# Loading node parts ahead of stores in one DMA queue, and a longer ring of scatter indices, in a graph-network kernel

## The chip, the cores and the metric

The kernel runs on one core of a Trainium2 chip. The metric is device time in microseconds (us), from the profiler and from timed runs. A core has five engines with in-order instruction streams that synchronise only by semaphores: TensorE (PE), VectorE (DVE), ScalarE (ACT), GpSimd (POOL) and SyncE (SP). SP computes nothing here: it issues DMA transfers into one queue and waits. POOL issues the indirect DMAs (scatter and gather).

## The reference, cut to what matters

Two graph layers over 3125 nodes of 256 features and 50000 edges, each followed by a layer norm. The edges come sorted by `dst`.

```
# layer 0
gathered = edge_weight[:, None] * x[dst]
agg = segment_sum(gathered, src)
x = layernorm(x + relu(agg @ K + bias))
# layer 1
m = relu(concat(x[src], x[dst], edge_attr) @ eW1 + eb1) @ eW2 + eb2
agg = segment_sum(m, dst)
h_upd = relu(concat(x, agg) @ nW1 + nb1) @ nW2 + nb2
h = layer_norm(x + h_upd) * gamma + beta
x = layernorm(x + h)
```

In layer 0 the sum runs over `src`, which is in no order, so that messages are scattered by index into tables in DRAM.

## The kernel before, in words

The 50000 edges are 392 tiles of 128. The nodes are padded to 25 blocks of 128. The work runs in four stages, each a block in which every engine has its own program.

**Stage 1, neighbours.** 188 tiles are treated as dense one-hot products that add into the SBUF tensor `M`. The other 204 tiles are treated in 51 quads of four: DVE builds one-hots and scatter indices, PE forms messages, ACT copies them to SBUF (`messages`, line 684), and POOL adds each tile's 128 message rows by an indirect DMA into one of three tables in DRAM (line 828), 204 scatters in all. DVE's `indices(k)` writes quad k's indices into `idx`, a ring of three quads; from the fourth quad on it first waits until the four scatters of quad k-3, which read that slot, have landed (line 583). The message ring `msg` has three quads too, and ACT waits for the same scatters before it overwrites a slot (line 683). DVE runs a quad ahead of PE and ACT in program order. After the indices of quad k stand on DVE the one-hots of the next quad and the key rows and sums of the dense tiles.

**Stage 2, node parts and heads.** The 25 node blocks are taken in seven parts of 1, 2, 3, 4, 5, 5 and 5 blocks (`parts`). SP's `chunk(c)` loads part c: three table pieces and the piece of `x`, into one of two buffers; from part 2 on it waits on `n_acc` until DVE has summed part c-2, whose buffer it takes. DVE's `sums(c)` (lines 1222 to 1227) waits for the part and adds it up; `offset` and `spread` prepare the normalisation. The order on DVE is sums of part c+1, offset of part c, spread of part c+1. ACT then normalises each block (`norm`, line 1324), PE transposes it (line 1395), and PE multiplies it by two weight halves: the heads A and B (line 1405), in the order of `ab_ops`: A0 A1 A2 A3 B0 A4 A5 B1 A6 A7 B2 and so on, with B11 to B24 at the end. ACT evacuates each head into a ring of six slots (`ring`, line 1335), and SP stores it to DRAM (line 1152). SP's program is one list: loads of parts, loads of edge weights and first edge rows (`edge_weights`, `dst_rows`, `features`), and the 50 stores, each behind a wait on `n_ev` for its evacuation.

**Stage 3, messages of layer 1.** POOL gathers rows of the A table once all A stores have landed; PE, DVE and ACT form and sum the messages of 392 tiles. It starts with rows of the B table.

**Stage 4, update.** Matrix products over all nodes, the norms, and the output.

Of the kernel before, what the change touches and what calls it, by code (L numbers as in the profile page):

```python
# [28 lines left out]
I32 = mybir.dt.int32  # L29
# [4 lines left out]
P = 128  # L34
# [16 lines left out]
def build(nc, a, out, n_nodes, n_tiles):  # L51
# [9 lines left out]
    TA = 4 * QA  # L61
    NGAT = 22
    ND_Q = 2
    NQ = 4
    LEAD = 6

# [30 lines left out]
    ND = 188  # L97
# [17 lines left out]
    table = [nc.dram_tensor(f"table{r}_scratch", (TR, D), F32, kind="Internal").ap() for r in range(TABLES)]  # L115
# [8 lines left out]
    with ctx:  # L124
        def sb(c, name, shape, dt=F32):
            return c.enter_context(nc.sbuf_tensor(name, shape, dt))
# [4 lines left out]
        def sem(name):  # L131
            return ctx.enter_context(nc.semaphore(name))

        def sems(name, n):
            return [sem(f"{name}{i}") for i in range(n)]
# [160 lines left out]
        q_add = sems("q_add", 12)  # L296
# [38 lines left out]
        table_of = [i % 2 for i in range(6)] + [2 - (i - 6) % 3 if TABLES == 3 else i % TABLES for i in range(6, 4 * NQD)]  # L335
        last_of = [max([z for z in range(i) if table_of[z] == table_of[i]], default=-1) for i in range(4 * NQD)]

        def neighbour_fast():
            st = ExitStack()
            with st:  # L340
# [36 lines left out]
                junk = sb(st, "junk_q", [P, 4, P])  # L377
                dup = sb(st, "dup_q", [P, 2, 4])
                jump = sb(st, "jump_q", [P, 2, 4])
                idx = sb(st, "idx_q", [P, 12], I32)  # L380
                pick = sb(st, "pick_q", [P, 2, P])
                msg = sb(st, "msg_q", [P, 12, D])
                sq = sb(st, "sq_d", [P, 4, P])
# [9 lines left out]
                with nc.Block() as block:  # L393
# [57 lines left out]
                    def _(dve):  # L451
# [121 lines left out]

                        def indices(k):

                            r, s, t = k % 2, 4 * (k % 3), ND + 4 * k
                            dve.wait_ge(q_dup, 4 * k + 4)
                            dve.scalar_tensor_tensor(jump[:, r, :], dup[:, r, :], 1.0, spare_c[:, t:t + 4], ALU.min,
                                                     ALU.mult).then_inc(q_jump, 1)
                            dve.wait_ge(q_jump, k + 1)  # L580
                            if k >= 3:
                                for j in range(4):
                                    dve.wait_ge(q_add[s + j], 16 * (k // 3))
                            dve.tensor_tensor(idx[:, s:s + 4], jump[:, r, :], src_c[:, t:t + 4], ALU.add).then_inc(q_idx, 1)

                        def key_rows(t):
# [30 lines left out]
                        for s in range(-4, 4 * NQD + 8):  # L617
                            k, j = s // 4 + 1, s % 4
# [192 lines left out]
                    @block.gpsimd  # L811
                    def _(pool):
                        pool.iota(it_i[:, :], [[1, KC]], base=0, channel_multiplier=0).then_inc(s_iota, 1)
                        pool.iota(ip_i[:, :], [[0, 1]], base=0, channel_multiplier=1).then_inc(s_iota, 1)
                        for i, g in enumerate(x_order):
                            pool.wait_ge(s_xcp, (i + 1) * BPI)
                            pool.dma_start(xk_d[g * NPI:(g + 1) * NPI, :].rearrange("(s p) c -> p s c", p=P),
                                           aggd[:, g * BPI:(g + 1) * BPI, :]).then_inc(s_xst[g], 16)
                        for i in range(4 * NQD):
                            k, s = i // 4, i % 12  # L820
                            if i % 4 == 0:
                                pool.wait_ge(q_msgc, k + 1)
                                pool.wait_ge(q_idx, k + 1)
                            if last_of[i] >= 0:
                                pool.wait_ge(q_add[last_of[i] % 12], 16 * (last_of[i] // 12) + 16)
                            else:
                                pool.wait_ge(s_tables[table_of[i]], 16)
                            pool.indirect_dma_start(table[table_of[i]][:, :], bass.IndirectOffsetOnAxis(ap=idx[:, s:s + 1], axis=0),  # L828
                                                    msg[:, s, :], None, compute_op=ALU.add).then_inc(q_add[s], 16)
                        for s in range(12):  # L830
                            pool.wait_ge(q_add[s], 16 * len(range(s, 4 * NQD, 12)))
# [200 lines left out]
        parts = []  # L1032
        for n in (1, 2, 3, 4, 5, 5, 5):
            parts.append((sum(x for _, x in parts), n))
        NPC = len(parts)
# [31 lines left out]
        m_wc = sem("m_wc")  # L1067
        m_ea = sems("m_ea", NQ)
        m_drow = sems("m_drow", ND_Q)
        m_win = sems("m_win", 8)  # L1070
# [13 lines left out]
        def message_sum(first_pass):  # L1084
            st = ExitStack()
            with st:
                tag = "a" if first_pass else "b"
                lhs = sb(st, "lhs_m" + tag, [P, 4 * NQ, P])
                rhs = sb(st, "rhs_m" + tag, [P, 8, HID])
                drow = sb(st, "drow_m" + tag, [SW, 4 * ND_Q, P], I32)  # L1090
                hot = sb(st, "hot_m" + tag, [P, 4 * NQ, SW])
                part = flat[:, 0:PARTS].rearrange("p (i r s c) -> p i r s c", i=2, r=TABLES, c=D)
# [11 lines left out]
                with nc.Block() as block:  # L1104
                    @block.sync
                    def _(sp):
                        def chunk(c):
                            u, n = parts[c]
                            rows = slice(u * P, (u + n) * P)
                            if c >= 2:  # L1110
                                sp.wait_ge(n_acc, c - 1)
                            for r in range(TABLES):
                                sp.dma_start(part[:, c % 2, r, 0:n, :], table[r][rows, :].rearrange("(s p) c -> p s c", p=P)
                                             ).then_inc(n_in[c % 2], 16)
                            sp.dma_start(h[:, u:u + n, :], a["x"][rows, :].rearrange("(s p) c -> p s c", p=P)).then_inc(n_in[c % 2], 16)

                        def edge_weights():
                            for g in range(8):
                                sp.dma_start(rhs[SW:SW + EA, g, :], a["eW1"][2 * D:2 * D + EA, :]).then_inc(m_wc, 16)
                                sp.dma_start(rhs[SW + EA:SW + EA + 1, g, :], a["eb1"]).then_inc(m_wc, 16)  # L1120

                        def dst_rows(k):
                            t = 4 * k
                            q = t % (4 * ND_Q)
                            if k >= ND_Q:
                                sp.wait_ge(m_sq, t + 4 - 4 * ND_Q)
                            sp.dma_start(drow[:, q:q + 4, :], a["dst_row"][:, t * P:(t + 4) * P].rearrange("o (j e) -> o j e", e=P)
                                         .broadcast_to([SW, 4, P])).then_inc(m_drow[k % ND_Q], 16)

                        def features(k):  # L1130
                            t = 4 * k
                            q = t % (4 * NQ)
                            if k >= NQ:
                                sp.wait_ge(m_prod, t + 4 - 4 * NQ)
                            sp.dma_start(lhs[SW:SW + EA, q:q + 4, :], a["eaT"][:, t * P:(t + 4) * P].rearrange("f (j e) -> f j e", e=P)
                                         ).then_inc(m_ea[k % NQ], 16)

                        if first_pass:
                            chunk(0)
                            chunk(1)  # L1140
                            chunk(2)
                            edge_weights()
                            for k in range(NQ):
                                if k < ND_Q:
                                    dst_rows(k)
                                features(k)
                            for i, (z, b) in enumerate(ab_ops):
                                c = part_of[b]
                                if z == "A" and b == parts[c][0] and 1 <= c < NPC - 2:
                                    chunk(c + 2)  # L1150
                                sp.wait_ge(n_ev, i + 1)
                                sp.dma_start((A_d if z == "A" else B_d)[b * P:(b + 1) * P, :], ring[:, i % NR, :]).then_inc(n_st[i % NR], 16)
                            for r in range(NR):
                                sp.wait_ge(n_st[r], stored["B"][r])
                        else:
                            edge_weights()
                            for k in range(NQ):
                                if k < ND_Q:
                                    dst_rows(k)
                                features(k)  # L1160
                            sp.wait_ge(m_tab, MT)

                        for k in range(QT):
                            t = 4 * k
# [11 lines left out]
                            if first_pass and k in (40, 50, 60, 70):  # L1176
                                c = (k - 40) // 10
                                sp.dma_start(nw1[:, c, :], a["nW1"][c * P:(c + 1) * P, :]).then_inc(f_w, 16)
                            if first_pass and k in (45, 55):
                                c = 2 * ((k - 45) // 10)  # L1180
                                sp.dma_start(w2[:, c:c + 2, :], a["eW2"][c * P:(c + 2) * P, :].rearrange("(c p) n -> p c n", p=P)).then_inc(f_w, 16)
                            if first_pass and k in (65, 75):
                                c = 2 * ((k - 65) // 10)
# [305 lines left out]
        st = ExitStack()  # L1489
# [236 lines left out]
```

## Time and profile before

| | |
|---|---|
| median of 3 timed runs | 1422.27 us (1420.61 to 1426.5) |
| the profiled execution's own time | 1419.72 us |
| its span, first to last instruction | 1417.9 us |
| PE, DVE, ACT, POOL busy in the span | 82%, 55%, 48%, 54% |
| mean granted TensorE clock | 0.916 of full |

The busy shares are means over stages that have different limits, so they don't tell what a change in one stage is worth. In a row of the view by stretches stand, in this order: the stretch, its length, the busy time of PE, PE's weight loads (PEld), DVE, ACT and POOL with counts of instructions, then the granted clock, the busy share of the DMA engines and GB/s. A row of the view of groups by line ends with "busy us, mean ns of one | idle time of the engine just before them, and what ended it". A row of the timeline begins with start and length in us and ends in brackets with the idle time before it and what released it; SPq is SP's issue of DMAs. "xN" counts instructions; a matrix product of 512 columns in 32 bits appears as two.

### The profile page before, as it was taken

Reading aid. Unit: us, or ns where it says so; the run is one execution under the profiler, and the core shown is the slowest. Engines: PE = TensorE matmul, PEld = TensorE weight load, DVE = VectorE, ACT = ScalarE, POOL = GpSimd, SP = SyncE. Lnnn points to the kernel's source line nnn. Section 1 sums busy time; section 2 is a strip of 40 time slices with the busy share of each in tenths; the row PEclk is TensorE's granted clock in tenths of the full one; section 3 lists DMA queues with packets and bytes.
Section 4 is the critical chain, followed back from the end, with each engine's and each line's share of the span. In section 5 each row is a group of like instructions: output and inputs, shape, how many; then the busy total and the mean of one; then the engine's idle time right before and its main releaser. Section 6 shows DMA issues by size and latency. Waiting matters only on the chain. (4 is left out here: it accounts for less than half of the span.)

```text
span 1417.9 us, 21487 instructions
## 1 busy us (share of the span) xinstructions
PE 1156.3 (82%) x4757; PEld 520.1 (37%) x4757; DVE 778.4 (55%) x2205; ACT 676.7 (48%) x1668; POOL 766.5 (54%) x649
## 2 busy tenths in 40 slices
PE   5476778777989144797999999999989899699996
PEld 4343433333666112333222222222233333255554
DVE  7498889887433224411555555555556466323344
ACT  2355554444333022344667776777778688211000
POOL 0288888878887200014677777777766564203222
PEclk9788798789999676898999999999999899899998
DMA  9677877768776554437788888888999787001000
GB/s 343 235 119 122 134 125 123 115 100 127 119 118 98 135 174 145 163 134 244 223 259 252 250 252 265 263 263 262 261 275 271 224 266 227 22 15 37 25 15 32
DMA packets 134058, 242.17 MB, mean 171 GB/s; under 512 B 23492, under 2 KB 72005, under 8 KB 133148
## 3 DMA queue, kind: packets, MB, share of 16 engines
q0 software_dynamic: 62512, 136.01, 41.4%
q1 hardware_dynamic: 70444, 94.28, 22.0%
q10 hardware_dynamic: 960, 10.35, 1.8%
q8 instruction: 44, 0.72, 0.2%
q14 instruction: 98, 0.80, 0.2%
HBM read 184.00 MB, written 56.56 MB: 170 GB/s over the span
## 5 line engine op out<-in xcount | busy, mean ns | idle before, releaser
L1429 PE MATMUL ps_p_ma<-rhs_ma,lhs_ma 97*128 97x512 f32 x784 | 406.0, 627 | 40.6 <-DVE gatA L1280 18.0
L1207 POOL DMA_INDIRECT gatA<-A_scratch,sci x324 | 310.1, 957 | 200.0 <-PE ps_a_ma L1440 84.2
L828 POOL DMA_INDIRECT table_scratch<-msg_q,idx_q x204 | 329.7, 1616 | 90.7 <-issue 55.8
L1366 ACT ACTIVATE gatA<-gatA 128x512 f32<-128x512 f32 x324 | 200.3, 618 | 125.8 <-DVE gatA L1280 125.8
L1280 DVE TENSOR_TENSOR gatA<-ps_p_ma,gatA 128x512 f32<-128x512 f32 x324 | 214.7, 681 | 59.9 <-PE ps_p_ma L1429 59.7
L1429 PEld LDWEIGHTS ps_p_ma<-rhs_ma,lhs_ma 97*128 97x128 f32 x784 | 122.3, 191 | 279.1 <-issue 180.5
L748 PE MATMUL ps_k_d<-kr_d,lw_d 128*128 128x250 f32 (+3 forms) x376 | 154.3, 527 | 66.2 <-DVE M L606 41.8
L1298 DVE TENSOR_TENSOR M<-ps_t_ma,M 128x128 f32 x264 | 75.2, 285 | 135.3 <-PE ps_t_ma L1448 131.0
L1356 ACT ACTIVATE lhs_ma<-drow_ma,nwin 32x128 f32<-32x128 int32 (+1 forms) x264 | 116.0, 439 | 9.0 <-DMA drow_ma<-in_dst_row 8.9
L748 PEld LDWEIGHTS ps_k_d<-kr_d,lw_d 128*128 128x128 f32 x376 | 71.5, 223 | 123.3 <-issue 66.3
L1440 PE MATMUL ps_a_ma<-gatA,hot_ma 128*32 128x512 f32 x648 | 101.3, 607 | 3.0 <-ACT gatA L1366 3.0
L1405 PE MATMUL ps_p_ma<-wab,aggd 128*128 128x512 f32 x200 | 100.0, 648 | 0.0
L1567 ACT ACTIVATE uT<-ps_z,nb 128x512 f32<-128x512 f32 (+1 forms) x28 | 18.0, 641 | 164.5 <-PE ps_z L1538 164.5
L1362 ACT ACTIVATE lhs_ma<-lhs_ma 32x128 f32<-32x128 f32 (+1 forms) x264 | 90.8, 344 | 0.3
L684 ACT COPY msg_q<-ps_m_q 128x1024 f32<-128x1024 f32 x51 | 51.6, 1012 | 82.2 <-PE ps_m_q L769 81.5
L790 PE MATMUL ps_g_d<-xkd,mt_d 128*128 128x256 f32 x300 | 76.2, 394 | 13.7 <-DVE aggd L615 10.9
L591 DVE TENSOR_SCALAR kr_d<-iotaK,key,w_c 128x250 f32<-128x250 f32 (+3 forms) x188 | 85.4, 476 | 0.0
L1274 DVE TENSOR_TENSOR hot_ma<-iota,relS 128x128 f32<-128x128 f32 x98 | 27.9, 285 | 104.3 <-PE ps_a_ma L1440 104.2
L1654 POOL TENSOR_TENSOR rstd<-vare,half 128x4 f32<-128x4 f32 (+1 forms) x14 | 14.5, 1034 | 125.4 <-DVE vare L1601 125.4
L1207 POOL DMA_INDIRECT wab<-A_scratch,sci x68 | 65.1, 957 | 28.7 <-issue 15.6
L1395 PE MATMUL ps_t_ma<-ident,M 128*128 128x128 f32 x50 | 11.9, 325 | 78.8 <-ACT M L1324 78.8
L663 ACT ACTIVATE sq_d<-iotaK,nlo 128x128 f32<-128x128 f32 x188 | 74.0, 394 | 0.0
(154 smaller groups left out, 1523.3 us busy)
## 6 DMA issues: line engine op xcount, KB each, us to landing
rhs_ma<-B_scratch SPq DMA_DIRECT2D x264, 64.0 KB
srow_q<-in_src_row SPq DMA_DIRECT2D x51, 256.0 KB
lhs_ma<-in_eaT SPq DMA_DIRECT2D x98, 128.0 KB, 4.2
table_scratch<-M ACTq DMA_DIRECT2D x3, 3328.0 KB, 16.2
win_q<-xk_scratch SPq DMA_DIRECT2D x204, 32.0 KB
A_scratch<-wts SPq DMA_DIRECT2D x25, 256.0 KB, 2.0
B_scratch<-wts SPq DMA_DIRECT2D x25, 256.0 KB, 4.5
drow_ma<-in_dst_row SPq DMA_DIRECT2D x98, 64.0 KB
```

What stands on the lines that cost most here:

```text
L591: dve.tensor_scalar(kr[:, t % 4, 0:n], iotaK[:, 0:n], key[:, t:t + 1], w_c[:, t:t + 1], ALU.is_equal, ALU.mult).then_inc(d_kr, 1)
L748: pe.matmul(ps_k[:, g % 2, 0:n], lw[:, t % 4, :], kr[:, t % 4, 0:n], start=t == dense_tiles[g][0], stop=t == dense_tiles[g][-1]).then_inc( ...
L790: pe.matmul(ps_g[:, 0:D], mt[:, u % 3, z * P:(z + 1) * P], xkd[:, c, :], start=c == 0, stop=c == KT - 1).then_inc(d_gm, 1)
L828: pool.indirect_dma_start(table[table_of[i]][:, :], bass.IndirectOffsetOnAxis(ap=idx[:, s:s + 1], axis=0), msg[:, s, :], None, compute_op= ...
L1207: pool.indirect_dma_start(gat(t), None, A_d[:, :], bass.IndirectOffsetOnAxis(ap=sci[:, t:t + 1], axis=0)).then_inc(m_gat[t % NGAT], 16)
L1280: dve.tensor_tensor(gat(t), ps_p[:, t % 4, :], gat(t), ALU.add).then_inc(m_join, 1)
L1356: act.activation(lhs[0:SW, q:q + n, :], drow[:, d:d + n, :], ACT.Square, bias=nwin[0:SW, t:t + 1]).then_inc(m_sq, n)
L1362: act.activation(lhs[0:SW, q:q + n, :], lhs[0:SW, q:q + n, :], ACT.Relu, bias=1.0, scale=-1.0).then_inc(m_pick, n)
L1366: act.activation(gat(t), gat(t), ACT.Relu).then_inc(m_relu, 1)
L1405: mm = pe.matmul(ps_p[:, i % 4, :], aggd[:, b, c * P:(c + 1) * P], (wa if z == "A" else wb)[:, c, :], start=c == 0, stop=c == 1)
L1429: pe.matmul(ps_p[:, t % 4, :], lhs[0:SW + EA + 1, t % (4 * NQ), :], rhs[0:SW + EA + 1, b % 8, :], start=True, stop=True).then_inc(m_prod, 1)
L1440: pe.matmul(ps_a[j * SW:(j + 1) * SW, o % 2, :], hot[:, t % (4 * NQ), :], gat(t), start=r == 0, stop=r == len(sum_tiles[4 * o]) - 1).then_ ...
```

## The change

It has two parts that don't touch each other. In stage 1 the index ring has six quads instead of three, so that `indices(k)` waits for the scatters of quad k-6. The ring of messages stays at three. In stage 2 SP issues the first five parts one behind another ahead of all stores, each as soon as its buffer is free; parts 5 and 6 follow ahead of the stores of A3 and A6; and the loads of edge weights, first edge rows and features move from behind part 2 to just ahead of the store of B2.

```diff
+    IQ = 6
-                idx = sb(st, "idx_q", [P, 12], I32)
+                idx = sb(st, "idx_q", [P, 4 * IQ], I32)
-                            r, s, t = k % 2, 4 * (k % 3), ND + 4 * k
+                            r, s, t = k % 2, 4 * (k % IQ), ND + 4 * k
-                            if k >= 3:
+                            if k >= IQ:
                                 for j in range(4):
-                                    dve.wait_ge(q_add[s + j], 16 * (k // 3))
+                                    dve.wait_ge(q_add[4 * (k % 3) + j], 16 * ((k - IQ) // 3 + 1))
-                            pool.indirect_dma_start(table[table_of[i]][:, :], bass.IndirectOffsetOnAxis(ap=idx[:, s:s + 1], axis=0),
+                            pool.indirect_dma_start(table[table_of[i]][:, :], bass.IndirectOffsetOnAxis(ap=idx[:, i % (4 * IQ):i % (4 * IQ) + 1], axis=0),
-                            chunk(0)
-                            chunk(1)
-                            chunk(2)
-                            edge_weights()
-                            for k in range(NQ):
-                                if k < ND_Q:
-                                    dst_rows(k)
-                                features(k)
+                            for c in range(5):
+                                chunk(c)
                             for i, (z, b) in enumerate(ab_ops):
                                 c = part_of[b]
-                                if z == "A" and b == parts[c][0] and 1 <= c < NPC - 2:
-                                    chunk(c + 2)
+                                if z == "A" and b == parts[c][0] and 2 <= c < NPC - 3:
+                                    chunk(c + 3)
+                                if z == "B" and b == 2:
+                                    edge_weights()
+                                    for k in range(NQ):
+                                        if k < ND_Q:
+                                            dst_rows(k)
+                                        features(k)
                                 sp.wait_ge(n_ev, i + 1)
```

The line numbers after the change are one higher. SP's program before, from the end of the edge loads to the load of part 4 (`M<-table_scratch` and `M<-in_x` are a part's pieces, 4x256 and 5x256 its blocks; `A_scratch<-wts` is the store of an A head):

```order
L1127 DMA drow_ma<-in_dst_row 32x512
L1135 DMA lhs_ma<-in_eaT 64x512 x3
L1152 DMA A_scratch<-wts 128x512 [waits n_ev]
L1113 DMA M<-table_scratch 128x4x256 [waits n_acc]
L1113 DMA M<-table_scratch 128x4x256 x2
L1115 DMA M<-in_x 128x4x256
L1152 DMA A_scratch<-wts 128x512 [waits n_ev] x2
L1113 DMA M<-table_scratch 128x5x256 [waits n_acc]
L1113 DMA M<-table_scratch 128x5x256 x2
L1115 DMA M<-in_x 128x5x256
```

And SP's program now, from part 3 on:

```order
L1114 DMA M<-table_scratch 128x4x256 [waits n_acc]
L1114 DMA M<-table_scratch 128x4x256 x2
L1116 DMA M<-in_x 128x4x256
L1114 DMA M<-table_scratch 128x5x256 [waits n_acc]
L1114 DMA M<-table_scratch 128x5x256 x2
L1116 DMA M<-in_x 128x5x256
L1153 DMA A_scratch<-wts 128x512 [waits n_ev] x3
L1114 DMA M<-table_scratch 128x5x256 [waits n_acc]
L1114 DMA M<-table_scratch 128x5x256 x2
L1116 DMA M<-in_x 128x5x256
```

Parts 3 and 4 stood behind the edge loads and the waits for the evacuations of A0 and A2; now only their own waits on `n_acc` stand ahead of them.

The second place is around the store of B2. Before, SP had only stores there, from part 5 (loaded ahead of A6) on:

```order
L1113 DMA M<-table_scratch 128x5x256 [waits n_acc]
L1113 DMA M<-table_scratch 128x5x256 x2
L1115 DMA M<-in_x 128x5x256
L1152 DMA A_scratch<-wts 128x512 [waits n_ev] x2
L1152 DMA B_scratch<-wts 128x512 [waits n_ev]
```

Now part 6 is loaded ahead of A6, and behind A7 the edge loads begin (`rhs_ma<-in_eW` and `rhs_ma<-in_eb` alternate eight times):

```order
L1114 DMA M<-table_scratch 128x5x256 [waits n_acc]
L1114 DMA M<-table_scratch 128x5x256 x2
L1116 DMA M<-in_x 128x5x256
L1153 DMA A_scratch<-wts 128x512 [waits n_ev] x2
L1120 DMA rhs_ma<-in_eW 64x512
L1121 DMA rhs_ma<-in_eb 1x512
```

The store of B2 now stands behind 22 loads that wait for nothing.

## Rows read from the trace of the kernel before

**Rows 1.** Busy time of the engines by stretches.
```profile
62.00:184.00 122.00, 85.63 (x551) 47.45 (x552) 101.30 (x350) 65.85 (x202) 98.93 (x61) 0.80 0.78 130
...
286.00:344.00 58.00, 42.38 (x243) 19.10 (x243) 52.95 (x179) 28.32 (x90) 45.35 (x28) 0.91 0.73 112
...
400.00:469.00 69.00, 60.48 (x378) 43.71 (x377) 21.77 (x97) 21.64 (x38) 54.19 (x35) 1.00 0.71 102
...
662.00:1230.00 568.00, 525.33 (x1833) 167.08 (x1834) 317.36 (x752) 403.25 (x979) 355.56 (x371) 0.98 0.80 240
```

**Rows 2.** Groups by line: the scatters, and the writing of indices.
```profile
L828 POOL DMA_INDIRECT table_scratch<-msg_q,idx_q x204 | 329.7, 1616 | 90.7 <-issue 55.8 <-ACT msg_q L684 25.5 <-DMA table_scratch<-msg_q,idx_q 9.4
...
L584 DVE TENSOR_TENSOR idx_q<-jump_q,src_c 128x4 int32<-128x4 f32 x51 | 8.3, 163 | 26.8 <-DMA table_scratch<-msg_q,idx_q 25.5
```

**Rows 3.** Timeline of POOL: the first scatter, a typical one, two that waited.
```profile
61.95 1.74 POOL L828 DMA_INDIRECT table_scratch<-msg_q,idx_q  x1 [13.73 <-ACT msg_q L684]
...
283.56 1.54 POOL L828 DMA_INDIRECT table_scratch<-msg_q,idx_q  x1 [0.30 <-issue]
286.63 1.62 POOL L828 DMA_INDIRECT table_scratch<-msg_q,idx_q  x1 [1.52 <-ACT msg_q L684]
...
430.66 1.54 POOL L828 DMA_INDIRECT table_scratch<-msg_q,idx_q  x1 [2.39 <-ACT msg_q L684]
```

**Rows 4.** Timeline of DVE: the longest wait of the indices.
```profile
363.76 0.16 DVE L584 TENSOR_TENSOR idx_q<-jump_q,src_c 128x4 int32<-128x4 f32 x1 [3.38 <-DMA table_scratch<-msg_q,idx_q]
```

**Rows 5.** Groups by line from 479 to 600 us: the sums and the transposes.
```profile
L1224 DVE TENSOR_TENSOR M<-M 128x1280 f32<-128x1280 f32 (+4 forms) x14 | 15.6, 1111 | 66.3 <-DMA M<-in_x 66.0
...
L1395 PE MATMUL ps_t_ma<-ident,M 128*128 128x128 f32 x36 | 9.0, 340 | 74.1 <-ACT M L1324 74.1
```

**Rows 6.** Timeline: loads of parts 2, 3 and 4, edge loads, sums.
```profile
485.99 1.42 SPq L1113 DMA_DIRECT2D M<-table_scratch  x3
...
487.99 0.64 SPq L1119 DMA_DIRECT2D rhs_ma<-in_eW  x1
...
489.73 0.69 DVE L1226 SCALAR_TENSOR_TENSOR M<-M 128x512 f32<-128x512 f32 x1
...
493.16 1.95 DVE L1224 TENSOR_TENSOR M<-M 128x768 f32<-128x768 f32 x2 [1.47 <-DMA M<-in_x]
...
496.14 0.96 DVE L1226 SCALAR_TENSOR_TENSOR M<-M 128x768 f32<-128x768 f32 x1
...
497.95 1.78 SPq L1135 DMA_DIRECT2D lhs_ma<-in_eaT  x3
...
502.58 1.60 SPq L1113 DMA_DIRECT2D M<-table_scratch  x3
...
512.17 2.48 DVE L1224 TENSOR_TENSOR M<-M 128x1024 f32<-128x1024 f32 x2 [13.40 <-DMA M<-in_x]
...
522.83 1.67 SPq L1113 DMA_DIRECT2D M<-table_scratch  x3
...
532.84 3.02 DVE L1224 TENSOR_TENSOR M<-M 128x1280 f32<-128x1280 f32 x2 [13.61 <-DMA M<-in_x]
```

**Rows 7.** Timeline: normalisation of blocks 3, 15, 19, 20, 21, and a restarted head.
```profile
517.28 0.60 ACT L1324 ACTIVATE M<-M,shift_ma,rstd_ma 128x256 f32<-128x256 f32 x1 [11.79 <-DVE shift_ma L1249]
...
518.41 3.39 PE L1405 MATMUL ps_p_ma<-wab,aggd 128*128 128x512 f32 x4
...
587.72 0.60 ACT L1324 ACTIVATE M<-M,shift_ma,rstd_ma 128x256 f32<-128x256 f32 x1 [4.29 <-DVE shift_ma L1249]
...
604.08 0.60 ACT L1324 ACTIVATE M<-M,shift_ma,rstd_ma 128x256 f32<-128x256 f32 x1
...
607.73 0.60 ACT L1324 ACTIVATE M<-M,shift_ma,rstd_ma 128x256 f32<-128x256 f32 x1
...
611.06 0.60 ACT L1324 ACTIVATE M<-M,shift_ma,rstd_ma 128x256 f32<-128x256 f32 x1
```

**Rows 8.** The stores of heads, line 1152: us from issue to landing.
```profile
DMA to landing us min/median/max: 2.0/3.2/8.3
```

## The prediction

> **What bounds the kernel now.** The page's chain of the work that ended last is of little use here: it goes back only to the start of stage 4, all PE. So I took the stretches first, then the groups by line, then the timeline at each wait that ends last.
>
> Stage 1 runs at the pace of POOL. A scatter takes 1.62 us on average [rows 2], a typical one 1.54 with 0.30 ahead of it [rows 3], and POOL is busy 98.93 of 122 us in the stretch from 62 us [rows 1]. Of its 90.7 us idle at the scatters, 25.5 are waits for ACT's copy of the messages [rows 2]; 13.73 of these stand before the first scatter [rows 3]. The other waits come where another engine is slow: around 286 us, where DVE is busy 52.95 of 58 us, and around 430 us, where PE is busy 60.48 of 69 [rows 1, 3]. DVE itself stands 25.5 us at the writing of indices, because the scatters of three quads before have not landed [rows 2].
>
> Stage 2 should run at the pace of PE, and doesn't. DVE waits 66.0 us for node parts and PE's transposes wait 74.1 us for the normalisation [rows 5]. The reader is to see why in the timeline: part 3 is issued at 502.58, though its buffer came free when the sum of part 1 ended at 489.73 + 0.69 = 490.42 [rows 6]. Between stand the edge loads, from 487.99 to 497.95 + 1.78 = 499.73, and the wait for the evacuation of A0. DVE then stands 13.40 us, and the same recurs with each later part (13.61 us at part 4). Stage 3 is PE's again, busy 525.33 of 568 us [rows 1], and nothing in the change touches it but its start.
>
> **The loads ahead of the stores.** I follow the normalisation of blocks, since PE's heads follow it at a fixed distance.
>
> Part 3 is issued at 490.42 and needs what it needed before, 512.17 - 502.58 = 9.59 us, so it lands at 500.0; part 2, ahead of it in the queue, has landed by 493.16 [rows 6]. The normalisation of block 3 came 517.28 - 512.17 = 5.11 us behind the landing [rows 6, 7]: 505.1. I take 505.5, since ACT is then just through with A1. Before, it was 517.28.
>
> From there two steps alternate when nothing is missing: 611.06 - 607.73 = 3.33 us for an A head alone, and 607.73 - 604.08 = 3.65 us where a B head follows [rows 7]. From block 3 to block 19 are 16 steps, 7 of them with a B head: 7 x 3.65 + 9 x 3.33 = 55.5 us. Block 19 is normalised at 561.0, and before at 604.08: 43.1 us earlier. Behind block 19 both kernels run alike. This includes the slow restarts after a long pause, such as the head at 518.41, whose products alone take 3.39 us, as long as a whole step; they go with the pauses.
>
> This holds if the other parts land in time. Part 4 can be issued once part 2 is summed, at 496.14 + 0.96 = 497.10. It needs 532.84 - 522.83 = 10.01 us when it is alone [rows 6], so it lands between 507.1 and, if it starts only where part 3 lands, 510.0. Sums and statistics of five blocks take an estimated 5/4 of 5.11 us, 6.4. Block 6 is then ready between 513.5 and 516.4, and wanted at 505.5 + 3.33 + 3.33 + 3.65 = 515.8: a wait of 0 to 0.6 us. Part 5 is issued when A2 is evacuated, about 509, lands about 520 and is ready at 526.4; block 10 is wanted at 529.8. Part 6, issued about 521, is ready at about 537.4; block 15 is wanted at 547.1. So three parts have 0 to 10 us to spare, and DVE's sums are hidden behind PE.
>
> The edge loads take the same 11.7 us of SP's time, now at about 526 to 538, between the stores of A7 and B2. What is queued behind them are stores, and behind these ACT, which needs the slot of B2 again six evacuations later: 2 x (3.33 + 3.65) = 14.0 us. The store leaves 11.7 us late and lands 2.0 to 8.3 us after that [rows 8], so ACT, and with it PE, waits 0 to 6.0 us; at the median of 3.2 it is 0.9. Only stage 3 needs the edge loads, and they are there long before.
>
> Stores also queue behind loads of parts. I read the longest landing, 8.3 us, that way [rows 8], against 2.0 for the quickest. The longest needs 10 of a ring's 14 us, so I cost it at nothing; if loads of two parts stood ahead of a store, it would be 6 us.
>
> Together: 43.1 - 0.3 - 0.9 = 41.9; I take **41 us**, between 36 and 43.
>
> **The ring of indices.** The upper bound is what POOL waits for messages after the start: 25.5 - 13.73 = 11.8 us [rows 2, 3] in 11 waits (the row counts 12 with the first), less the 0.30 us that each scatter has anyway: 8.5 us. The lower bound is nothing, since ACT's copies still wait for the scatters of quad k-3, one quad later in program order than DVE did. What the longer ring does is let DVE and PE go on while ACT waits: at present DVE stands at the index of quad k while PE still wants its key rows for that same quad. That is about a quad of lead, 4 x (1.54 + 0.30) = 7.4 us, in hand where DVE falls behind near 286 us, and it takes DVE's stalls of up to 3.38 us [rows 4] out of the sums that PE waits for later. The waits shown are 1.2 and 2.1 us over the usual 0.30, much shorter than the lead, so I take **6 us**. The extra 12 columns of indices cost no instruction.
>
> **The sum.** 1419.72 - 41 - 6 = 1372.7 us for an execution like the profiled one, which lies 2.55 us below the median of the timed runs. So the forecast is **1375 us**.
>
> **The rivals.**
> - *The ring gives nothing*: ACT's wait takes the place of DVE's, and PE stalls through ACT. For it speaks that both wait for the same scatters; against it the quad between them. 1422.3 - 41 = 1381.
> - *The queue is too slow for loads and stores together*: if a part of five blocks took 20 us instead of 10 in the company of others, part 4 would land at 517, part 5 at 537 and part 6 at 557. Blocks 6, 10 and 15 would come 7, 6 and 3 us late, 16 in all: 1391. For it speaks that 9.9 MB now come nearly in one piece; against it that a part alone gets 2.6 MB in 10 us already with the latency counted.
> - *The edge loads, or loads of two parts ahead of a store, hold the ring of slots*: 6 us, 1381. For it speaks the longest landing [rows 8]; against it that A3 to A7 are due 14 us after their stores leave. By the Trainium skill (DMA: Bandwidth & Descriptors, Queues, rings and completion order) each DMA engine consumes a queue's descriptors in ring order, which speaks against large loads ahead of stores. By that rule alone the time would be this rival's 1381; the trace agrees with the order, in that no store landed later than 8.3 us.
> - *No effect*: the loads would have to be held by `n_acc`, not by the stores. The 12 us between 490.42 and 502.58 speak against it. 1422.
> - *Slower*: scatters grow longer when DVE no longer pauses beside them. They take 98.93/61 = 1.62 us where DVE is busy 83%, and 54.19/35 = 1.55 where it is 32% [rows 1]. To eat up the gain, 47/204 = 0.23 us more would be needed in each, a mean of 1.85; at 2.0 the time is 1375 + 204 x 0.38 = 1453. The slope seen, 0.07 us for half of DVE's time, speaks against it. The Trainium skill (GPSIMD Engine Reference, 1. Specifications) has GpSimd's SBUF interfaces shared with VectorE; the trace shows the sign of it and no more than this size.
>
> **How the numbers follow.** The forecast has 0.62, the ring without gain 0.14, the slow queue 0.14, the held slots 0.06, no effect 0.02, slower 0.02. The bounds give 1422.3 - 43 - 8.5 = 1371 at the lower end; with some 4 us for the spread of runs I set 1367, and 1391 takes in the slow queue. The forecast's own range is 1371 to 1383. Half a per cent, 7 us, is about what a measurement can tell from no change: faster by more 0.96, within 0.02, slower by more 0.02.
>
> **What would show it.** DVE's wait for parts falls from 66 to under 20 us, the transposes' wait from 74.1 by 35 or more. Part 3 is issued about 490.4 and part 4 about 497.1 after the same start of stage 2, and no head from A3 on takes 3 us. ACT shows at most one wait for a store, near B4. At the indices DVE waits little or not at all, POOL's waits for messages fall towards 14 to 17 us, and the mean scatter stays under 1.66 us. Stage 3 keeps its 568 us and stage 4 its length. The prediction is wrong if parts 5 or 6 land later than 524 and 540 on this scale, if the stall behind the edge loads passes 6 us, or if stage 3 grows.

## The result and the profile after

The changed kernel took 1373.73 us (median of 4 runs, 1373.01 to 1377.01), the kernel before 1421.44 us beside it (4 runs). The ratio is 0.9669, with an interval of 0.9631 to 0.9707: 47.7 us less, where 47 were forecast. The profiled execution took 1377.01 us, its span is 1375.2 us, 42.7 less than before. Stage 2, from the first load of a part to the first product of stage 3, gives 39.9 us of these: 662.40 - 479.06 = 183.3 us before, 621.05 - 477.62 = 143.4 us after. Its start came 1.4 us earlier, and the stages behind it took 1.4 us less. Line numbers are one higher than before. The two ends of stage 2, before and after:

```profile
479.06 2.27 SPq L1113 DMA_DIRECT2D M<-table_scratch  x3
...
662.40 12.57 PE L1429 MATMUL ps_p_ma<-rhs_ma,lhs_ma 97*128 97x512 f32 x22 [10.42 <-DMA rhs_ma<-B_scratch]
```

```profile
477.62 2.40 SPq L1114 DMA_DIRECT2D M<-table_scratch  x3
...
621.05 11.90 PE L1430 MATMUL ps_p_ma<-rhs_ma,lhs_ma 97*128 97x512 f32 x22 [10.62 <-DMA rhs_ma<-B_scratch]
```

The stretches, with the columns of [rows 1]:

```profile
62.00:184.00 122.00, 85.17 (x576) 48.02 (x576) 104.70 (x365) 63.77 (x202) 97.29 (x58) 0.80 0.78 129
...
620.00:1188.00 568.00, 527.18 (x1834) 167.69 (x1835) 317.61 (x752) 403.04 (x979) 355.26 (x371) 0.97 0.81 240
```

The second row is stage 3: PE is busy 527.18 us of 568, beside 525.33 before. Nothing was given back there. Stage 2 alone, of the kernel before and then of the changed one, in the same columns:

```profile
479.00:662.00 183.00, 106.27 (x250) 45.59 (x250) 56.95 (x97) 53.52 (x107) 27.79 (x29) 0.80 0.55 185
```

```profile
477.60:621.00 143.40, 98.49 (x250) 42.56 (x250) 56.96 (x96) 53.09 (x107) 27.76 (x29) 0.88 0.70 237
```

Every engine does the same work (PE 250 products and transposes in both). PE's busy time fell by 7.8 us, as the granted clock rose from 0.80 to 0.88. The DMA engines moved 237 GB/s instead of 185.

The groups of these two stretches that waited, and from the whole span the groups of stage 1 that answer to [rows 2], all of the changed kernel:

```profile
L1225 DVE TENSOR_TENSOR M<-M 128x1280 f32<-128x1280 f32 (+4 forms) x14 | 15.5, 1110 | 19.3 <-DMA M<-in_x 19.0
...
L1396 PE MATMUL ps_t_ma<-ident,M 128*128 128x128 f32 x50 | 11.1, 306 | 49.1 <-ACT M L1325 49.1
...
L829 POOL DMA_INDIRECT table_scratch<-msg_q,idx_q x204 | 332.7, 1631 | 87.2 <-issue 56.0 <-ACT msg_q L685 15.1 <-DMA table_scratch<-msg_q,idx_q 13.4
...
L585 DVE TENSOR_TENSOR idx_q<-jump_q,src_c 128x4 int32<-128x4 f32 x51 | 8.3, 163 | 2.2 <-DMA table_scratch<-msg_q,idx_q 0.4
...
L685 ACT COPY msg_q<-ps_m_q 128x1024 f32<-128x1024 f32 x51 | 51.6, 1012 | 132.5 <-DMA table_scratch<-msg_q,idx_q 79.9 <-PE ps_m_q L770 52.0
```

DVE waits 19.0 us for parts instead of 66.0 [rows 5], and nothing to speak of at the indices (0.4 for 25.5). POOL's waits for messages fell from 25.5 to 15.1 us, which is the one wait before the first scatter (62.44 us, [15.14 <-ACT msg_q L685]). In their place ACT now waits 79.9 us for scatters at its copy, and POOL 13.4 for its own transfers (9.4 before).

The timeline of stage 2: issues of parts 3, 4 and 6 and of the edge loads, and the sums of parts 3 to 6.

```profile
489.31 1.46 SPq L1114 DMA_DIRECT2D M<-table_scratch  x3
...
496.59 1.50 SPq L1114 DMA_DIRECT2D M<-table_scratch  x3
...
498.52 2.48 DVE L1225 TENSOR_TENSOR M<-M 128x1024 f32<-128x1024 f32 x2 [0.29 <-DMA M<-in_x]
506.75 3.02 DVE L1225 TENSOR_TENSOR M<-M 128x1280 f32<-128x1280 f32 x2 [1.17 <-DMA M<-in_x]
520.83 3.02 DVE L1225 TENSOR_TENSOR M<-M 128x1280 f32<-128x1280 f32 x2 [5.56 <-DMA M<-in_x]
...
522.84 1.66 SPq L1114 DMA_DIRECT2D M<-table_scratch  x3
528.10 0.64 SPq L1120 DMA_DIRECT2D rhs_ma<-in_eW  x1
...
533.11 3.02 DVE L1225 TENSOR_TENSOR M<-M 128x1280 f32<-128x1280 f32 x2 [3.76 <-DMA M<-in_x]
...
538.14 1.79 SPq L1136 DMA_DIRECT2D lhs_ma<-in_eaT  x3
539.97 0.58 SPq L1153 DMA_DIRECT2D B_scratch<-wts  x1
```

The waits of 13.40 and 13.61 us [rows 6] are 0.29 and 1.17 now. Of the rest, 5.56 and 3.76 us stand at parts 5 and 6, well ahead of the blocks that need them, and 8.2 us at the first three parts, where 7.3 us stood before. The normalisations of blocks 2 to 5, then 15 and 19:

```profile
501.94 0.60 ACT L1325 ACTIVATE M<-M,shift_ma,rstd_ma 128x256 f32<-128x256 f32 x1
506.96 0.60 ACT L1325 ACTIVATE M<-M,shift_ma,rstd_ma 128x256 f32<-128x256 f32 x1
510.30 0.60 ACT L1325 ACTIVATE M<-M,shift_ma,rstd_ma 128x256 f32<-128x256 f32 x1
513.63 0.60 ACT L1325 ACTIVATE M<-M,shift_ma,rstd_ma 128x256 f32<-128x256 f32 x1
...
548.55 0.60 ACT L1325 ACTIVATE M<-M,shift_ma,rstd_ma 128x256 f32<-128x256 f32 x1
...
562.52 0.60 ACT L1325 ACTIVATE M<-M,shift_ma,rstd_ma 128x256 f32<-128x256 f32 x1
```

None from block 2 on has a wait in brackets, and the steps are 3.33 and 3.65 us (562.52 - 506.96 = 55.56 for 16 steps; 55.5 were forecast). Only the step from block 2 to 3 is longer, 5.02 us.

### The profile page after: what moved, and what is told of

Read it like the earlier page. It is cut to its first block and busy times, and to the rows that moved or that the text cites. A ratio compares the mean times of both kernels' runs of the same rounds, so it can differ in the third digit from the quotient of the medians.

```text
span 1375.2 us, 21481 instructions
## 1 busy us (share of the span) xinstructions
PE 1143.6 (83%) x4757; PEld 516.2 (38%) x4757; DVE 778.9 (57%) x2205; ACT 670.5 (49%) x1668; POOL 769.2 (56%) x649
## 5 line engine op out<-in xcount | busy, mean ns | idle before, releaser
L749 PE MATMUL ps_k_d<-kr_d,lw_d 128*128 128x250 f32 (+3 forms) x376 | 149.0, 517 | 67.4 <-ACT lw_d L671 31.5
L685 ACT COPY msg_q<-ps_m_q 128x1024 f32<-128x1024 f32 x51 | 51.6, 1012 | 132.5 <-DMA table_scratch<-msg_q,idx_q 79.9
L1406 PE MATMUL ps_p_ma<-wab,aggd 128*128 128x512 f32 x200 | 93.0, 610 | 0.0
L1655 POOL TENSOR_TENSOR rstd<-vare,half 128x4 f32<-128x4 f32 (+1 forms) x14 | 14.5, 1034 | 124.6 <-DVE vare L1602 124.6
L572 DVE SCALAR_TENSOR_TENSOR junk_q<-srow_q,src_c,tri 128x128 f32<-128x128 int32 x204 | 67.8, 344 | 0.0
```

What stands on the lines that cost most here:

```text
L749: pe.matmul(ps_k[:, g % 2, 0:n], lw[:, t % 4, :], kr[:, t % 4, 0:n], start=t == dense_tiles[g][0], stop=t == dense_tiles[g][-1]).then_inc( ...
L1406: mm = pe.matmul(ps_p[:, i % 4, :], aggd[:, b, c * P:(c + 1) * P], (wa if z == "A" else wb)[:, c, :], start=c == 0, stop=c == 1)
```

## The experiments

The theory: the two parts add up, 41 us from the loads and 6 from the ring. The loads' gain comes from part 3 and its successors leaving earlier; the edge loads are free where they now stand, as long as the slots cover them. The rivals: the ring gives nothing of its own, or the place of the edge loads is what matters in the one or the other way. The first four kernels ran together (the kernel before beside them: 1420.27 us, median of 17 runs), and so did the last four (1420.83 us, 11 runs). Differences in us are of medians; the ratios of the record are not quotients of these medians, and in the first four they come out 0.0002 to 0.0025 higher.

### Each part alone

```diff
-    IQ = 6
+    IQ = 3
```

is the loads alone, made from the changed kernel:

> The loads ahead of the stores alone, the index ring at three quads. The forecast's split (loads 41 us, ring 6) expects 41 us less than before, about 1380, a ratio of 0.971. The rival, that the loads are all of the gain and the ring's waits only come back elsewhere on POOL, expects 46 to 48 us less, about 1374, 0.967. On both, stage 2 from its first load to the first product of stage 3 takes about 143 us in place of 183, and DVE again waits some 25 us at the indices.

Measured: 1379.17 us, ratio 0.9721 (0.9689 to 0.9753), 41.1 us less than before. Stage 2 takes 628.79 - 485.67 = 143.1 us, as expected, and DVE waits 31.0 us at the indices. The ring alone is the kernel before with IQ = 6 and the lines of the diff that use it:

> The index ring of six quads alone, the loads in their old order. The forecast's split expects 6 us less than before, 1415, 0.996. The rival, that POOL's waits for messages come back as longer scatters and waits for tables, expects 0 to 2 us less, 0.999 to 1.000; then the idle time of POOL on messages falls to the one wait before the first scatter, but the mean scatter rises by about 15 ns and the waits for scatters by about 4 us, as in the trace of the changed kernel.

Measured: 1412.8 us (12 runs), ratio 0.9949 (0.9927 to 0.997): 7.5 us less, between 4.3 and 10.4. Together 41.1 + 7.5 = 48.6, and both parts in one kernel gave 47.7. Within the spread of the runs the two gains add up, and both terms had about the right size. The scatters with the loads alone, then with the ring alone:

```profile
L829 POOL DMA_INDIRECT table_scratch<-msg_q,idx_q x204 | 332.5, 1630 | 95.4 <-issue 59.0 <-ACT msg_q L685 26.4 <-DMA table_scratch<-msg_q,idx_q 10.0
```

```profile
L829 POOL DMA_INDIRECT table_scratch<-msg_q,idx_q x204 | 330.2, 1618 | 86.6 <-issue 54.8 <-DMA table_scratch<-msg_q,idx_q 17.0 <-ACT msg_q L685 14.5
```

With three quads POOL waits 26.4 us for ACT's messages, much as in [rows 2]; with six it waits 14.5, of which 13.92 stand before the first scatter. The wait for POOL's own transfers is larger with six quads, 17.0 for 10.0. In single profiles the start of the last scatter moves by several us from run to run: with three quads it is 467.08 (before) and 473.70, with six 462.98 to 465.69 in seven profiles, 463.79 in the middle. The profile of the changed kernel above, the latest of these seven, shows only 1.4 us of the ring's gain. That is part of why its span fell by 42.7 us and the medians by 47.7. Stages 3 and 4 move too: in the ten profiles they take 745.6 to 755.5 us together, and the two profiles of the first section are near the upper end. A single profile therefore can't give the ring's size. With the ring alone the span is 9.9 us shorter than before, but only 3.4 us of that lie ahead of stage 2; 3.0 lie in stage 2 and 3.5 behind it, which the ring doesn't touch. What stands for the ring is the 4.3 to 10.4 us of the timed runs; the traces add that POOL waits less for messages.

### The edge loads back in their old place

```diff
 for c in range(5):
     chunk(c)
+    if c == 2:
+        edge_weights()
+        for k in range(NQ):
+            if k < ND_Q:
+                dst_rows(k)
+            features(k)
...
-    if z == "B" and b == 2:
-        edge_weights()
-        ...
```

> The changed kernel with the edge loads back in their old place, behind part 2 and ahead of part 3. If part 3 has no time to spare, as the forecast has it, the 11.7 us of issue delay part 3 from about 490 to 500 and all behind it: 9 to 12 us more than the changed kernel, about 1384, 0.974 of the kernel before. If the heads of A0 and A1 cover the delay, it is the time of the changed kernel, 0.967.

Measured: 1378.7 us, ratio 0.9724 (0.9697 to 0.9751), by medians 41.6 us less than before, where the changed kernel has 47.7. Stage 2 takes 624.84 - 475.07 = 149.8 us, 6.3 more than in the changed kernel and less than the 9 to 12 that I had put on record. Part 3 is issued 8.6 us later after the stage's start than in the changed kernel, and it shows at its sum:

```profile
504.45 2.48 DVE L1225 TENSOR_TENSOR M<-M 128x1024 f32<-128x1024 f32 x2 [8.20 <-DMA M<-in_x]
```

```profile
509.56 0.60 ACT L1325 ACTIVATE M<-M,shift_ma,rstd_ma 128x256 f32<-128x256 f32 x1 [6.16 <-DVE shift_ma L1250]
```

The normalisation of block 3 comes 34.5 us after the stage's start, in the changed kernel 29.3: 5.2 later, not 8.6. In the changed kernel it didn't wait for part 3 but for the evacuation of A1; that slack took up the rest. So neither expectation held: the slack covered a part of the delay and not all of it. Most of the loads' gain comes from part 3 and its followers passing the stores, and some 6 us of it from the edge loads' new place (6.3 in stage 2, 6.1 by medians).

### Sixteen more small loads ahead of the edge loads

Sixteen loads of a few rows into a tile that nothing reads, just ahead of the edge loads; the products wait for them as well.

```diff
+    for g in range(16):
+        sp.dma_start(spare[0:EA, g, :], a["eW1"][2 * D:2 * D + EA, 0:8]).then_inc(m_wc, 16)
     edge_weights()
```

> The changed kernel with 16 more small loads, read by nobody, ahead of the edge loads, some 8 us of issue: the block in front of the store of B2 grows from 11.7 to about 20 us. By the forecast's account the slots of the evacuation ring cover 14.0 us less the landing of 3 to 4, so ACT and PE wait about 20 + 3.2 - 14.0 = 9 us (6 to 14) and the time is 9 us above the changed kernel, about 1383. If something else gives more cover, it is 0 to 2 us above it.

Measured: 1383.7 us, ratio 0.9767 (0.9738 to 0.9796), 36.6 us less than before by medians, so 11.1 us of the 47.7 are lost; 9 had been forecast. Stage 2 takes 152.3 us, 8.9 more. The sixteen loads took SP 10.5 us. SP's rows and ACT's copy that waited (the small loads, the store of B2, the copy):

```profile
523.64 10.53 SPq L1149 DMA_DIRECT2D spare_ma<-in_eW  x16
...
545.99 0.58 SPq L1156 DMA_DIRECT2D B_scratch<-wts  x1
...
548.74 0.59 ACT L1339 COPY wts<-ps_p_ma 128x512 f32<-128x512 f32 x1 [11.03 <-DMA B_scratch<-wts]
```

ACT wanted the slot of B2 at 548.74 - 11.03 = 537.71, 14.07 us after the block began; the cover was forecast at 14.0. The store left 22.35 us after the block's beginning and its slot came free 2.75 us later. At this copy ACT otherwise stands 0.63 us for PE's product, so the stores cost it 11.03 - 0.63 = 10.4 us. The 8.9 us by which stage 2 grew agree with that: the head of A1 took 1.88 us in this profile and 3.37 in that of the changed kernel, and 8.9 + 1.5 = 10.4. By the same sum the changed kernel wants the slot at 528.10 + 14.07 = 542.17 and has PE's product at 542.80, so the store of 539.97 has to land in 2.8 us. It did: ACT's copy began at 542.80. When the changed kernel was profiled once more, the copy waited 0.75 us for the store in place of 0.63 for PE. The edge loads fill the cover almost exactly.

### All heads of B between those of A

With the parts in time, stage 2 goes at the steps of 3.33 and 3.65 us, and then does fourteen B heads at 1.72 us each. Two kernels move eleven of these heads between the A heads. The first also spreads the edge loads in ten groups over the stores of B12 to B21 (`edges(n)` issues group n); the second leaves them in one block ahead of B2. The changed kernel ran beside them.

```diff
-            if b % 2 and b >= 3:
-                ab_ops.append(("B", (b - 3) // 2))
-        ab_ops += [("B", b) for b in range((NB - 3) // 2, NB)]
+            if b >= 3:
+                ab_ops.append(("B", b - 3))
+        ab_ops += [("B", b) for b in range(NB - 3, NB)]
...
-    if z == "B" and b == 2:
-        edge_weights()
-        ...
+    if z == "B" and 12 <= b < 22:
+        edges(b - 12)
```

> The changed kernel once more, unaltered, as the measure for the three beside it on the same chip. Both theories: 44 to 49 us under the kernel before, ratio 0.965 to 0.970, as when it was first timed (0.9669).

Measured: 1372.76 us, ratio 0.9659 (0.9627 to 0.969).

> The changed kernel with a B head after every A head from A3 on (B0 after A3, three B's left for the end) and the edge loads in ten groups, one ahead of each store of B12 to B21. Theory, that stage 2 is now set by the chain from one normalization to the next and by the B heads left for the end, and no longer by a load: a step with a B head took 3.65 us, one without 3.33, a B head at the end 1.72; eleven B heads move from 1.72 each into steps that grow by 0.32, so stage 2 shrinks by 11 x 1.4 = 15 us, and the time by 12 to 18. Rival, that the transfers are the limit: two stores in each step lie behind parts 4 to 6 in the queue, the ring of six slots then covers three steps (11 us), and ScalarE waits for stores; the gain is under 8 us, and the trace shows over 7 us of waits of the L1339-like copy for stores.

Measured: 1357.7 us (1352.0 to 1363.16), ratio 0.9562 (0.9529 to 0.9595). That is 15.1 us under the changed kernel's 1372.76 (1366.57 to 1376.04), 1% of the time, and 63 us under the kernel before: the fastest kernel of this study. Stage 2 takes 602.35 - 475.38 = 127.0 us, against 619.00 - 476.00 = 143.0 in the changed kernel's second profile; 2.2 of these 16.0 us are shorter heads A0 and A1 (3.19 + 1.88 us against 3.62 + 3.62), to which I come below. ACT's copy of heads has no wait for a store:

```profile
ACT wts L1341 <- PE ps_p_ma L1411: 47.6, 50, 2.6
```

It is a row of the waits (us in total, times, the longest), and the only one of this line. So the transfers are not the limit, with two stores in each step behind loads of 2.6 MB. A store here lands as late as 8.4 us after its issue, and its slot is wanted later still.

> The heads interleaved as in the kernel beside it, but the edge loads in one block ahead of the store of B2, as in the changed kernel. B2 now comes after A5, one step later than... the eighth head from A3's on, and the block takes SyncE 11.7 us. Theory: stores come twice a step, so the six slots cover 3 steps, about 11 us, less the 3 us that a store takes to land; ScalarE stalls once for 3 to 5 us at the block, and the kernel is 8 to 13 us faster than the changed one, that is 3 to 5 us behind the one with the loads spread. Rival, that the transfers are the limit: no more than 5 us faster, and the one with the loads spread is no faster than this one.

Measured: 1372.85 us, ratio 0.9667 (0.9639 to 0.9695). Nothing is gained over the changed kernel; 8 to 13 us had been expected, so this one missed. Of the rival's two signs the first came true (no more than 5 us faster) and the second didn't: the kernel with the loads spread is 15.2 us faster than this one. SP's rows and ACT's copies show why:

```profile
520.78 0.64 SPq L1120 DMA_DIRECT2D rhs_ma<-in_eW  x1
...
532.58 0.58 SPq L1153 DMA_DIRECT2D B_scratch<-wts  x1
533.21 1.96 SPq L1114 DMA_DIRECT2D M<-table_scratch  x3
...
536.60 2.79 SPq L1153 DMA_DIRECT2D A_scratch<-wts  x1
```

```profile
535.78 0.59 ACT L1336 COPY wts<-ps_p_ma 128x512 f32<-128x512 f32 x1 [3.93 <-DMA B_scratch<-wts]
...
545.87 0.59 ACT L1336 COPY wts<-ps_p_ma 128x512 f32<-128x512 f32 x1 [9.23 <-DMA A_scratch<-wts]
```

The first wait is the expected one: the slot of B2 is wanted at 531.85, 11.07 us after the block began, and comes at 535.78. The second was overlooked. In this order part 6 leaves behind the block, at 533.21, and the store of A6 right behind part 6. A6 stood evacuated at 524.05, and its store left 12.55 us later, behind the block and the load. Issued at 536.60, when ACT wanted the slot (545.87 - 9.23 = 536.64), it frees the slot only at 545.87, 9.3 us later. The load ahead of it is through just then: DVE's sum of part 6 begins at 545.14. This is the rival of the held slots, with 13.2 us in two waits; stage 2 takes 618.55 - 476.75 = 141.8 us, 14.8 more than with the loads spread, 2.2 of them in longer heads A0 and A1. No run has this order of heads with part 6 ahead of the block, so how much the block alone would cost there stays open. In the changed kernel part 6 leaves 5.3 us ahead of the edge loads, and the longest landing of a store, again one right behind a load of a part, is 8.4 us; its slot was wanted later:

```profile
DMA to landing us min/median/max: 2.0/2.7/8.4
```

By the Trainium skill (DMA: Bandwidth & Descriptors, Queues, rings and completion order) each DMA engine takes a queue's descriptors in ring order; this trace agrees, with 9.2 us to landing for a store issued just behind a load of a part. What that costs hangs on the slots, which covered it in the changed kernel and not here.

### Nine quads

```diff
-    IQ = 6
+    IQ = 9
```

> The changed kernel with nine quads in the ring of scatter indices instead of six. Theory, that the ring stopped being the limit at six (VectorE's copy into it waited 0.4 us in all) and that the rest of the ring's gain is held back by the copies of messages, whose own ring has kept three quads and now waits for scatters (79.9 us in all, off the path): no change, within 1.5 us of the changed kernel. Rival, that the ring is still short: the scatters' waits for their own transfers (13.4 us) and the copies' waits shrink, and it is 3 to 6 us faster.

Measured: 1374.54 us, ratio 0.9676 (0.9646 to 0.9706), no difference from the 1372.76 beside it that these runs can tell. ACT's copy still waits for scatters:

```profile
L685 ACT COPY msg_q<-ps_m_q 128x1024 f32<-128x1024 f32 x51 | 51.6, 1012 | 121.2 <-PE ps_m_q L770 61.0 <-DMA table_scratch<-msg_q,idx_q 59.5
```

59.5 us, where the changed kernel's two profiles have 79.9 and 51.7. The ring of indices is out of the way with six quads. Whether a longer ring of messages would give more was not tried. POOL has little left to wait for: of its 88.2 us idle at the scatters in this kernel 56.0 are its own issue, 14.5 its transfers and 16.9 the messages, 14.95 of these ahead of the first scatter.

## Why the prediction was right, and where its steps were off

**The sum.** Loads 41 (measured alone 41.1), ring 6 (7.5, between 4.3 and 10.4), the forecast 1375 and the result 1373.73. Stages 3 and 4 together took 754.2 us, and 755.5 before, as said. That the forecast came within 1.3 us is partly luck. In three profiles with the changed loads (two of the changed kernel, one of the loads alone) stage 2 gave 39.9 to 40.3 us and not 41.9: in the profile shown its start gave 3.0 us less than forecast, which is the step that missed below, and the 1.2 us of waits set against the gain didn't come. The ring gave somewhat more than its term.

**Parts in time.** Part 3 was issued 11.7 us after the stage's start (forecast 11.4) and part 4 19.0 (18.0). Part 4's sum began at 506.75, part 5's at 520.83 and part 6's at 533.11; the bounds at which the prediction called itself wrong were 524 and 540 for the last two, which are 522.6 and 538.6 in this profile, as its stage 2 starts 1.4 us earlier. From issue to sum parts 4 to 6 took 10.2, 10.0 and 10.3 us beside the stores, where 10.01 had been taken from a part alone and the rival of the slow queue had 20. The steps of 3.33 and 3.65 us held to 0.1 us over 16 blocks.

**The start of block 3 missed.** I let it come 505.5 - 479.06 = 26.4 us after the stage's start, "since ACT is then just through with A1"; it came after 29.3. What failed is the size taken for the first two heads. A0's head took 3.62 us instead of 3.19, A1's 3.37 instead of 1.88, and block 1 was normalised 0.9 us later. So the 43.1 us at block 19 were (604.08 - 479.06) - (562.52 - 477.62) = 40.1; behind block 19 the two kernels ran alike, as said (58.3 and 58.5 us). The two heads of the changed kernel, and the clock around them:

```profile
497.80 3.62 PE L1406 MATMUL ps_p_ma<-wab,aggd 128*128 128x512 f32 x4
...
503.07 3.37 PE L1406 MATMUL ps_p_ma<-wab,aggd 128*128 128x512 f32 x4
```

```profile
486.00:497.00 11.00, 0.66 (x2) 0.29 (x2) 8.24 (x17) 1.30 (x3) 0.71 (x1) 0.50 0.98 319
497.00:502.00 5.00, 4.10 (x6) 1.49 (x6) 4.57 (x10) 1.18 (x4) 0.85 (x1) 0.50 0.87 271
502.00:507.00 5.00, 3.85 (x6) 1.49 (x6) 3.73 (x13) 1.44 (x5) 1.01 (x1) 0.59 1.02 332
507.00:520.00 13.00, 10.03 (x29) 4.51 (x30) 8.11 (x16) 5.79 (x13) 1.17 (x1) 1.00 0.74 241
```

PE had been busy 0.66 us in 11 and was granted 0.50, the level of 1.2 GHz; it came to 2.4 GHz at the end of A1. It differs between executions with early loads: A1's head took 1.88 us in four profiles and 3.37 or 3.62 in four others. The two heads alone make a range of 2.3 us (3.62 + 3.62 against 3.07 + 1.88), which I didn't give this step.

**The transposes' wait missed its mark.** It was to fall by 35 us or more; over the whole of stage 2 it fell from 78.8 to 49.1, that is 29.7 us. The waits before the first two blocks grew by 3.5 us, 2.6 of them before the stage's first load; and 7.8 us of the stage's 39.9 came as shorter products at the higher clock, which the mark left out. Inside the stage the sum closes: of the waits, 12.2 us before and 14.8 after lie ahead of the first load (the first transpose began at 491.27 after 24.39 us idle, and at 490.13 after 27.34), so 66.6 - 34.3 = 32.3 us less waiting and 7.8 less work.

**The edge loads.** Cover 14.0 us (14.07), stall 0.9 (none, and 0.1 in the second profile): right, with little to spare. **Stores behind loads** cost nothing, as said; the case in which they do has been shown above at 9.2 us. The prediction read the longest landing of 8.3 us as a store behind a load, and took the mere absence of a later one as agreement with the ring order, which by itself it isn't. The single issues bear the reading out: in the kernel before, the stores right behind parts 3, 4, 5 and 6 landed in 7.3, 7.7, 8.3 and 8.3 us, and no other store took over 6.6.

**The ring.** The bound of 8.5 us, POOL's waits for messages behind the first, did vanish in the profile shown; in the changed kernel's second profile 6.6 us of them are left. The mechanism behind it, a quad of lead for DVE and PE, was argued from the rows and no run tests it apart. A few us came back as waits of POOL for its own transfers: 9.4 and 10.0 us in the two profiles with three quads, 9.4 to 17.0 with six, 12.1 in the middle. I had not priced this.

**Longer scatters.** Their mean was 1.631 us in the changed kernel, under the 1.66 of the forecast. It was 1.616 and 1.630 with three quads, and 1.611 to 1.631 with six: the ring doesn't move it.

## What to carry to other kernels

On an in-order queue, put first what a waiting engine needs next, and let what is needed a stage later wait in the gaps. Count what the queue owes in between: the work behind the block is covered for as long as its ring of buffers lasts (here 14.07 us by six slots), and the cover shrinks when the ring turns faster (11.07 us when the six slots last three steps instead of four). A store right behind a large load lands about when the load does (7.3 to 8.3 us after its issue in the kernel before and 9.2 in the kernel with interleaved heads and the edge loads in one block, where a store with nothing ahead landed in 2.0), and this adds to whatever already held the store back; look for every such pair before moving either.

## What was not expected

- The second wait, of 9.2 us, in the kernel with interleaved heads and the edge loads in one block: moving the heads changed nothing about the loads, but put part 6 behind the block.
- The heads A0 and A1 after much the same idle time took 3.07 to 3.62 us and 1.88 to 3.62 us in different executions, the clock's rise coming before, in or after A1. Up to 2.3 us of stage 2 are decided by it.
- Six quads took DVE's wait of 25.5 us away but for 0.4, and ACT's copies took on 51 to 80 us of waits for the same scatters at no visible price, since ACT had that time.
